# Values' products in batches of eight, and q and k split straight from their banks

### What is the reference?

```python
f = c3.reshape(B, N, C)                       # N = 4096, C = 128
q = f @ Wq + bq;  k = f @ Wk + bk;  v = f @ Wv + bv
dot = jnp.einsum('bnd,bmd->bnm', q, k) / scale          # scale = 4
mask = jnp.tril(jnp.ones((N, N), jnp.float32), -1)
dot = dot - (1.0 - mask) * 10000000000.0
dot = dot - jnp.max(dot, axis=-1, keepdims=True)
e = jnp.exp(dot) * mask
probs = e / (jnp.sum(e, axis=-1, keepdims=True) + 1e-10)
atten = jnp.einsum('bnm,bmd->bnd', probs, v)
```

### What was edited?

Twelve exponential buffers stand in place of eight, and the values' products go eight units to a batch. Each 32-row quarter of q and k now holds all four pairs of high and low parts (16 rows), two rows for the maxima and, on the side of k, the values twice (8 rows): 26 rows. ScalarE writes the high parts alone, with a scale by row that is 0 or 1; VectorE adds the bias to the bank itself and subtracts what ScalarE wrote, so `qv`, `kv` and `fh` are gone. The maxima are split into high and low ahead of their transposition, and the fold is one VectorE addition. The values come from a product of the stacked k with a selection matrix in place of four transpositions of `kv`. The banks of q and k are free after `stack` (before: after ScalarE's second copy), and `stack` and `v` are placed anew.

```diff
-ESL = 8
-BATCH = 4
+ESL = 12
+BATCH = 8
-VROW = DK + 1
+FROW = DK * SPLIT * SPLIT
+VROW = FROW + SPLIT
+VQ = DV // 4
+ROWS = VROW + SPLIT * VQ
+STACK_LATER = 1
+V_PLACE = 0.425
-PLACES = {"qkv": 0.125, "stack": 0.2, "v": 0.425, "stats": 0.6, "ct": 0.725, "z": 0.75,
+PLACES = {"qkv": 0.125, "stats": 0.6, "ct": 0.725, "z": 0.75,
-HOLD = {"q": 2, "k": 2, "v": 0, "fold": 1, "mh0": 1, "mh1": 1, "ct": 0, "gram": 3, "zt": 0}
+HOLD = {"q": 4, "k": 4, "v": 0, "fold": 1, "mh0": 1, "mh1": 1, "ct": 0, "gram": 3, "zt": 0}
...
-    return sum(h + 1 for h in range(g)) + min(u // BATCH, g)
+    return sum(-(-len(score_units(h)) // BATCH) for h in range(g)) + u // BATCH
...
+        if g + 2 < GROUPS:
+            at = min(int(len(beside[g]) * PLACES["qkv"]) + STACK_LATER, len(beside[g]) - 1)
+            beside[g][at].append(("stack", g + 2))
+            beside[g][max(at, int(len(beside[g]) * V_PLACE))].append(("v", g + 2))
...
-        readers = {"q": q_high, "k": k_high, "v": v_out, "fold": fold_sum, "mh0": t_half, "mh1": t_out,
+        readers = {"q": q_st, "k": k_st, "v": v_out, "fold": qm_out, "mh0": t_half, "mh1": t_out,
...
             def v_turn(g):
-                pe.wait_ge(k_val.sem, k_val.at(g))
-                turn(("v", g), kv)
+                pe.wait_ge(k_st.sem, k_st.at(g))
+                bank = ring_bank(("v", g))
+                for t in range(NT):
+                    at = GT * g + 128 * t
+                    mm = pe.matmul(bank[:, DV * t:DV * t + DV], kst[:, at:at + 128], vsel[:, :], start=True, stop=True)
+                mm.then_inc(mmm.sem, 1)
...
             def qkv(g):
                 act.wait_ge(mmm.sem, mmm.at(midx[("q", g)]))
-                if g >= 2:
-                    act.wait_ge(qm_out.sem, qm_out.at(g - 2))
-                act.activation(qv[:, g % 2, :], ring(("q", g)), ACT.Identity, scale=0.25,
-                               bias=hb[:, 1:2]).then_inc(q_val.sem, 1)
                 if g:
                     act.wait_ge(q_st.sem, q_st.at(g - 1))
-                act.activation(qh[:, :], ring(("q", g)), ACT.Identity, scale=0.25,
-                               bias=hb[:, 1:2]).then_inc(q_high.sem, 1)
+                act.activation(qh[:, :], ring(("q", g)), ACT.Identity, scale=con[:, K_NQ:K_NQ + 1],
+                               bias=hb[:, 0:1]).then_inc(q_high.sem, 1)
...
-                act.activation(kv[:, :], ring(("k", g)), ACT.Identity, bias=cols[:, 4:5]).then_inc(k_val.sem, 1)
-                act.activation(kh[:, :], ring(("k", g)), ACT.Identity, bias=cols[:, 4:5]).then_inc(k_high.sem, 1)
+                act.activation(kh[:, :], ring(("k", g)), ACT.Identity, scale=con[:, K_NK:K_NK + 1],
+                               bias=hb[:, 2:3]).then_inc(k_high.sem, 1)
-            def foldhigh(g):
...
-                act.activation(fh[:, :], qv[:, g % 2, :], ACT.Copy).then_inc(fold_high.sem, 1)
...
             def stack(g):
-                dve.scalar_tensor_tensor(out=qst[:, g % 2, :], in0=qh[:, :].bitcast(F32), scalar=con[:, K_NQ:K_NQ + 1],
-                                         in1=qv[:, g % 2, :], op0=ALU.mult, op1=ALU.add).then_inc(q_st.sem, 1)
+                dve.scalar_tensor_tensor(out=qst[:, g % 2, :], in0=ring(("q", g)), scalar=hb[:, 1:2],
+                                         in1=qh[:, :].bitcast(F32), op0=ALU.add, op1=ALU.subtract).then_inc(q_st.sem, 1)
...
             def negmax(g):
...
-                dve.tensor_copy(dg[:, :, DK:QUAD + DK + 1:QUAD],
-                                nm[:, :].unsqueeze(2).broadcast_to([128, NT, 2])).then_inc(dg_out.sem, 1)
-            def fold(g):
+                split = dg[:, :, :].rearrange("p t (q n) -> p t q n", n=QUAD)
+                high = nmh[:, :].bitcast(F32).unsqueeze(2).broadcast_to([128, NT, 4])
+                dve.tensor_copy(split[:, :, :, FROW], high)
+                dve.tensor_tensor(split[:, :, :, FROW + 1], nm[:, :].unsqueeze(2).broadcast_to([128, NT, 4]), high,
+                                  ALU.subtract).then_inc(dg_out.sem, 1)
+            def foldq(g):
                 dve.wait_ge(mmm.sem, mmm.at(midx[("fold", g)]))
-                dve.tensor_tensor(qv[:, g % 2, :], ring(("fold", g)), qv[:, g % 2, :], ALU.add).then_inc(fold_sum.sem, 1)
-            def foldq(g):
...
-                dve.scalar_tensor_tensor(out=qm[:, g % 2, :], in0=fh[:, :].bitcast(F32), scalar=con[:, K_NQ:K_NQ + 1],
-                                         in1=qv[:, g % 2, :], op0=ALU.mult, op1=ALU.add).then_inc(qm_out.sem, 1)
+                dve.tensor_tensor(qm[:, g % 2, :], ring(("fold", g)), qst[:, g % 2, :].bitcast(F32),
+                                  ALU.add).then_inc(qm_out.sem, 1)
```

More of the change, by code:

```diff
@@ L97 @@
 C_BY_DVE = (2,)
-HOLD = {"q": 2, "k": 2, "v": 0, "fold": 1, "mh0": 1, "mh1": 1, "ct": 0, "gram": 3, "zt": 0}
-SLACK = {"negmax": 0.805, "fold": 0.637, "foldhigh": 0.541, "copy": 0.952, "foldq": 0.595, "mix": 0.397,
+HOLD = {"q": 4, "k": 4, "v": 0, "fold": 1, "mh0": 1, "mh1": 1, "ct": 0, "gram": 3, "zt": 0}
+SLACK = {"negmax": 0.805, "fold": 0.637, "copy": 0.952, "foldq": 0.595, "mix": 0.397,
          "z": 0.25, "gram": 0.431, "max": 0.376, "exp": 0.144, "qkv": 0.276, "stack": 0.332}
-K_ID, K_NQ, K_NK, K_DEN, K_POW, K_END = 0, 128, 129, 130, 131, 135
+K_ID, K_NQ, K_NK, K_DEN, K_POW, K_SEL, K_END = 0, 128, 129, 130, 131, 135, 151
 X_SEL, X_BACK, X_FOLD, X_RANK, X_OWN, X_END = 0, 128, 256, 320, 328, 344
@@ L140, in attention_steps @@
     out += [("max", 0, r, 0) for r in range(NT)]
-    out += [("negmax", 0), ("fold", 0), ("foldhigh", 0)]
+    out += [("negmax", 0), ("fold", 0)]
     out += [("foldq", 0)]
@@ L153, in attention_steps @@
         for name, part in PLACES.items():
-            if 0 <= later.get(name, g - 1) < GROUPS:
+            if name != "v" and 0 <= later.get(name, g - 1) < GROUPS:
                 place(g, part, (name, later.get(name, g - 1)))
+        if g + 2 < GROUPS:
+            at = min(int(len(beside[g]) * PLACES["qkv"]) + STACK_LATER, len(beside[g]) - 1)
+            beside[g][at].append(("stack", g + 2))
+            beside[g][max(at, int(len(beside[g]) * V_PLACE))].append(("v", g + 2))
     for g in range(1, GROUPS):
@@ L164, in attention_steps @@
             beside[h][u].append(st)
-        for n, name in enumerate(("negmax", "fold", "foldhigh", "foldq")):
+        for n, name in enumerate(("negmax", "fold", "foldq")):
             u = min(int(len(beside[g - 1]) * MAX_END) + FOLD_STEP * n, len(beside[g - 1]) - 1)
@@ L339, in program @@
         identr = sb("identr", [128, 128], F32R)
+        vsel = sb("vsel", [128, DV], F32R)
         maskr = sb("maskr", [128, 2, 128], F32R)
@@ L343, in program @@
         b3s = sb("b3s", [128, C])
-        qv = sb("qv", [128, 2, GT])
         qh = sb("qh", [128, GT], F32R)
-        kv = sb("kv", [128, GT])
         kh = sb("kh", [128, GT], F32R)
@@ L352, in program @@
         zl = sb("zl", [128, VW])
-        hb = sb("hb", [128, 2])
-        fh = sb("fh", [128, GT], F32R)
+        hb = sb("hb", [128, 3])
         mpart = sb("mpart", [128, 2, NT, GROUPS])
         nm = sb("nm", [128, NT])
+        nmh = sb("nmh", [128, NT], F32R)
         dg = sb("dg", [128, NT, 128])
@@ L387, in program @@
         mc, ms, ya, sg = (p[:, GT * k:GT * k + GT] for k in range(4))
-        w1f = qv[:, :, :].rearrange("p a n -> p (a n)")[:, 0:TAPS * 2 * C].rearrange("p (y f c) -> p y f c", y=TAPS, f=2)
-        w2f = ex[:, :, :].rearrange("p a n -> p (a n)")[:, 0:TAPS * 4 * C].rearrange("p (y f c) -> p y f c", y=TAPS, f=2)
+        w2f, w1f = (ex[:, :, :].rearrange("p a n -> p (a n)")[:, at:at + TAPS * 2 * c].rearrange(
+            "p (y f c) -> p y f c", y=TAPS, f=2) for at, c in ((0, 2 * C), (4 * GT, C)))
         w1r = c3[:, 0:9 * C].rearrange("p (y x c) -> p y x c", y=TAPS, x=TAPS)
@@ L456, in program @@
         smm = signal("scores")
-        q_val, q_high, q_st = (signal(n) for n in ("q_value", "q_high", "q_stacked"))
-        k_val, k_high, k_st = (signal(n) for n in ("k_value", "k_high", "k_stacked"))
+        q_high, q_st = (signal(n) for n in ("q_high", "q_stacked"))
+        k_high, k_st = (signal(n) for n in ("k_high", "k_stacked"))
         v_out = signal("v_out")
@@ L462, in program @@
         dg_out = signal("max_columns")
-        fold_sum, fold_high, qm_out = (signal(n) for n in ("fold_sum", "fold_high", "q_with_max"))
+        qm_out = signal("q_with_max")
         e_out = signal("exponentials")
@@ L1047, in w2_own @@
                 act.activation(identr[:, :], ident, ACT.Copy)
+                act.activation(vsel[:, :], con[:, K_SEL:K_SEL + DV], ACT.Copy)
                 act.activation(maskr[:, :, :].rearrange("p a n -> p (a n)"), zr[:, 0:2, :].rearrange("p a n -> p (a n)"),
@@ L1119, in qkv @@
                     act.wait_ge(k_st.sem, k_st.at(g - 1))
-                act.activation(kv[:, :], ring(("k", g)), ACT.Identity, bias=cols[:, 4:5]).then_inc(k_val.sem, 1)
```

(76 more changed lines are left out.)

### Where does the old version spend its time?

One profiled execution on the slowest core, in us unless ns is written; L12 is line 12 of the kernel. 1 busy time (PEld: TensorE's weight loads), 2 busy tenths in 40 slices (PEclk: granted clock), 3 DMA queues, 4 the chain that ended last, 5 costly groups with the idle time before them and its releaser, 6 DMA issues. The chain is left out here.

```text
span 401.0 us, 6503 instructions; the slowest of 8 cores (397.7 to 401.0 us)
## 1 busy us (share of the span) xinstructions
PE 351.2 (88%) x2414; PEld 255.4 (64%) x2414; DVE 270.8 (68%) x607; ACT 178.0 (44%) x306; POOL 131.8 (33%) x147
## 2 busy tenths in 40 slices
PE   5546889799999999999999988989998887998995
PEld 2546878697997897785776665555543576476222
DVE  4999965674974985865977967989940248664023
ACT  3343515154525435426436536555577505942001
POOL 0464575869663444231230121110201016800000
PEclk9876998999999999999999999999999998999999
DMA  7610110200000101000000004924910049919912
GB/s 194 179 33 2 34 34 0 83 2 2 0 2 0 29 2 26 2 0 29 1 2 26 2 0 152 314 87 150 332 70 1 2 138 299 332 42 330 318 48 105
DMA packets 8031, 34.09 MB, mean 85 GB/s; under 512 B 1344, under 2 KB 1984, under 8 KB 4800
## 3 DMA queue, kind: packets, MB, share of 16 engines
q1 hardware_dynamic: 8000, 33.68, 26.0%
HBM read 32.62 MB, written 1.05 MB: 84 GB/s over the span
## 5 line engine op out<-in xcount | busy, mean ns | idle before, releaser
L1139 ACT ACTIVATE ex<-ps 128x512 f32<-128x512 f32 (+1 forms) x136 | 75.0, 586 | 63.3 <-PE ps L799 47.5
L1359 DVE TENSOR_REDUCE mpart<-ps 128x1 f32<-128x512 f32 (+2 forms) x144 | 86.1, 637 | 17.2 <-PE ps L777 16.8
L703 PE MATMUL ps<-cp,w2s 128*128 128x256 f32 (+2 forms) x624 | 92.9, 285 | 3.6 <-DVE p L1317 2.1
L703 PEld LDWEIGHTS ps<-cp,w2s 128*128 128x128 f32 x624 | 83.8, 189 | 10.5 <-issue 5.1
L777 PE MATMUL ps<-kst,qst 128*128 128x512 f32 (+2 forms) x144 | 56.3, 407 | 0.4 <-ACT ex L1139 0.3
L799 PE MATMUL ps<-qm,kst 128*128 128x512 f32 (+2 forms) x144 | 53.3, 399 | 3.7 <-DVE qm L1390 2.9
L703 PE MATMUL ps<-xp,w1s 128*128 128x256 f32 (+1 forms) x252 | 41.2, 316 | 10.5 <-DVE xp L1295 8.1
L703 PEld LDWEIGHTS ps<-xp,w1s 128*128 128x128 f32 x252 | 36.8, 213 | 16.4 <-issue 9.6
L826 PE MATMUL ps<-ex,vs 128*17 128x512 f32 (+2 forms) x288 | 38.4, 562 | 3.5 <-ACT ex L1139 3.5
L799 PEld LDWEIGHTS ps<-qm,kst 128*128 128x128 f32 x144 | 26.4, 188 | 17.4 <-ACT ex L1139 8.5
L777 PEld LDWEIGHTS ps<-kst,qst 128*128 128x128 f32 x144 | 26.7, 188 | 16.1 <-ACT ex L1139 6.4
(11 more groups left out here) (198 smaller groups left out, 596.8 us busy)
## 6 DMA issues: line engine op xcount, KB each, us to landing
wa<-in_f SPq DMA_DIRECT2D x11, 1024.0 KB, 13.9
late<-in_f SPq DMA_DIRECT2D x6, 1024.0 KB, 15.0
xn<-in_x_nat SPq DMA_DIRECT2D x8, 256.0 KB, 3.2
zt<-in_f SPq DMA_DIRECT2D x2, 1024.0 KB, 7.8
T<-in_f SPq DMA_DIRECT2D x2, 1024.0 KB, 7.7
z<-in_f SPq DMA_DIRECT2D x2, 1024.0 KB, 11.0
xi<-in_x_cm SPq DMA_DIRECT2D x6, 320.0 KB, 3.1
T<-in_w SPq DMA_DIRECT2D x1, 1152.0 KB, 10.0
```

The source lines that it names most:

```text
L703: mm = pe.matmul(acc[:, a, dst, :], w[:, wi, dy, form, lo:lo + C], x[:, xi_, src, form, :], start=(m == wi == xi_ == 0), stop=(m >= HALF - ...
L1139: act.activation(ex[:, n % ESL, 0:w], ring(("exp", g, u))[:, 0:w], ACT.Exp).then_inc(e_out.sem, 1)
L1359: dve.tensor_reduce(mpart[:, g % 2, r, c:c + 1], ring(st)[:, 0:w], AX.X, ALU.max).then_inc(smax.sem, 1)
```

### How fast was the old version?

| | before |
|---|---|
| time, median of 3 runs (lowest to highest) | 404.66 us (403.19 to 410.34) |
| the profiled execution: its time, its span | 402.92 us, 401.0 us |
| TensorE products busy | 351.2 us, 88% |
| TensorE weight loads busy | 255.4 us, 64% |
| VectorE busy | 270.8 us, 68% |
| ScalarE busy | 178.0 us, 44% |
| GpSimd busy | 131.8 us, 33% |
| granted TensorE clock, slowest core (mean) | 0.969 |

### What happened to the run time?

New time over old: 1.0078, so slower.

The changed kernel takes 406.86 us (median of 7 runs, 405.60 to 413.02) beside 404.66 us before (median of 7, 402.43 to 410.34). The ratio is 1.0078, with a 95% interval of 1.0053 to 1.0103: slower by 0.8%, about 3.1 us, where 401.0 us was forecast. Medians here are over all runs, while ratios leave out the runs in which one die ran longer at a lower clock. The profiled execution took 406.86 us, with a span of 404.9 us on its slowest core.

A forecast was written before the change was run, and what follows sets the result against it. TensorE was taken to bound the kernel from about 80 to 315 us. Gains of 2.4, 2.0 and 0.7 less 1.4 us made 3.7 us, from 404.66 to 401.0 us, between 396.0 and 406.0.

The forecast's parts named there:

- 12 merges there save 2.4 us.: Values' products before the last group: batches fall from 28 to 16, each merge saving an estimated 0.2 us, 2.4 us gained.
- The shorter way from the maxima to the scores for the exponentials: Path to the next group's first exponent scores loses a VectorE sum and ScalarE rounding, gains two small operations: 2.0 us gained.
- With freer engines against longer holds I count 0.7 us gained.: Splitting q and k: two of four ScalarE copies a group go, two of five banks stay held for VectorE; 0.7 us gained.
- The last group: Nothing fills gaps there: three bursts of eight cost 0.4 to 0.6 us, the longer last batch 0.9; together 1.4 us lost.
- The way to the other side: Slower if longer bursts and held banks stall the five-bank ring: 0.47 us for 20 batches, 9.4 us, about 409 us.

### Why was the prediction wrong?

The kernel became slower by 0.78%, about 3.1 us, and the forecast was 3.7 us faster. The main cause is that the change gave VectorE two new ways to hold up TensorE through the five PSUM banks that the scores share. One is a stall of 2.0 us on the bank that holds q, with a half-clock stretch behind it on six of eight cores; with VectorE's `stack` step alone moved ahead of the step in front of it, both go, and the time between the copies of the attention sums gets 3.8 us shorter. The other is that bursts of eight values' products leave VectorE without scores in the late groups; with batches of four and nothing else changed, the ratio to the kernel before falls from 1.0078 to 1.0027 (1.0004 to 1.0050).

The account goes by seven stretches, from one of ScalarE's eight copies of a group's attention sums to the next, and by the time from the first convolution product to the first product of q. In us, against the kernel before: the setup ahead of q +1.05; the new form of q and k without its stall -3.65 (seven stretches of 186.65 against 190.30, with batches of four); the stall +3.8; eight instead of four +2.0 in the first six stretches and +0.45 in the last. That makes +3.7, against the 3.1 of the ratio; single executions of one kernel differ by more than the rest.

Point by point.

- "12 merges there save 2.4 us." This step failed. The size of the merge was right: the values' products took 35.3 us of TensorE instead of 38.4, 3.1 us less for 16 merges, 0.19 each. What failed was to take it for time saved wherever TensorE looked busy: over the six stretches before the last, eight lost 2.0 us against four. In the first three it does gain 1.6 us; in the next three it loses 3.6, because VectorE, at 0.64 us for a maximum, runs dry behind a burst of 1.85 us. With half of each maximum left out, eight beat four, 393.64 against 396.86 us. TensorE's high busy share had hidden that VectorE paces these stretches.
- The shorter way from the maxima to the scores for the exponentials, put at 2.0 us. Right in size as far as the wait goes: TensorE's wait for `qm` fell from 2.9 to about 1.0 us. It is part of the 3.65 us that the new form gains; the other parts were not measured one by one.
- "With freer engines against longer holds I count 0.7 us gained." This step failed most. The hold was named but not followed to its end: which VectorE step reads the bank last, and what stands ahead of it in VectorE's order. The stack, which reads the bank, stood behind the mix, the step that divides the attention sums, and the mix itself waits for TensorE; all eight cores waited 2.0 us, and the stall cost 3.8 us with its clock, all of what the new form gains. The Trainium skill, "TensorE: Matmul & The Clock Gate", section "Architectural detail: the array is 16× 32×32, not 1× 128×128", says that ScalarE and VectorE work their queues strictly in order. This trace agrees: the stack ran at 184.69 us behind steps that started at 182.20, though VectorE had stood idle for 1.95 us before them.
- The clock was in no term. After the 2.0 us wait the granted clock of one core was 0.56 and 0.59 over 4 us, and six of eight cores lost 1.5 us more than the two whose clock stayed at 1.00. The Trainium skill, "TensorE: Matmul & The Clock Gate", section "Part 1: The HAM clock gate (the "warmup" mystery)", names an idle level of 1.2 GHz and a busy one of 2.4 GHz. The trace agrees: behind the wait, core 4 shows a granted clock of 0.50 from 188 to 190 us and 1.00 again from 192.
- The setup was in no term. Three small VectorE operations, about 1 us together, came straight ahead of the first product of q, and TensorE's wait there grew from 0.69 us to 1.68. Done some 5 us earlier, in a VectorE gap, they cost nothing (43.72 against 43.65 us to the first q).
- The last group, put at 1.4 us lost, cost 0.45. Its parts were sized right: 5.48 us for eight units against a forecast of 5.5 (5.31 for two batches of four), and 1.89 us for the last batch instead of 1.03. What was left out is that the first burst of eight starts 0.71 us sooner after the copy than the second batch of four did (4.77 against 5.48 us on core 3), with no batch of four ahead of it.
- The way to the other side, longer bursts and held banks that stall the ring, is what happened. It was sized as one wait of 0.47 us per batch, 9.4 us in all; the runs show one long stall with its clock, 3.8 us, and 3.6 us in the three stretches that VectorE paces.

### What carries over to other kernels?

Before a reader of a shared buffer is moved to another engine, list what that engine does ahead of it, in order, and what those steps wait for: here one step's place in VectorE's list was worth 3.8 us, and with it and the setup put right, and with batches of four, the new form was faster than the kernel before (ratio 0.9939, 0.9903 to 0.9975). A longer burst on one engine is free only while the buffers hold enough work for the others; compare the burst (here 1.85 us) with the work that the reader has in hand as it begins (here some 1.7 us of maxima of 0.64 us each), in each stage by itself. And read stages between events that repeat, here the eight copies: they showed differences of 0.3 us in single traces.

### What was not expected of the hardware?

Behind a single wait of 2.0 us, in a stretch that otherwise ran at a granted clock of 1.00, TensorE ran near half clock on six of eight cores, for about 1.5 us more of loss; on the two others the same wait had no such sequel. And a VectorE product of two single columns (128x1) took 0.69 us, where the two one-column operations behind it took 0.20 and 0.14. Done some 5 us earlier, behind another operation, it took 0.70 us as well, so its place is not the reason; the cause stays open.
